# A routed FFN kernel: which earlier additions a tile's scatter-addition waits for, and where its pad rows go

### What is the reference?

```python
x = x + _L0_ffn_ref(_L0_cond_ref(x, L0_cond_weights, itok_B_0_15), ...)
x = x + _L1_ffn_ref(_L1_cond_ref(x, L1_cond_A, L1_cond_B, itok_B_3_7), ...)

def _L1_ffn_ref(hidden_states, gate_w, bias, Wg, Wu, Wd, Sg, Su, Sd):   # E, TOPK = 16, 4
    scores = jax.nn.sigmoid(x @ gate_w.T) + bias
    topk_w, topk_idx = jax.lax.top_k(scores, TOPK)
    topk_w = topk_w / (jnp.sum(topk_w, axis=-1, keepdims=True) + 1e-20)
    cw = jnp.sum(jax.nn.one_hot(topk_idx, E, dtype=x.dtype) * topk_w[..., None], axis=1)
    g = jnp.einsum('th,eih->eti', x, Wg)
    u = jnp.einsum('th,eih->eti', x, Wu)
    z = jax.nn.silu(g) * u
    zw = z * cw.T[:, :, None]
    out = jnp.einsum('eti,ehi->th', zw, Wd)
    out = out + jax.nn.silu(x @ Sg.T) * (x @ Su.T) @ Sd.T
    return out.reshape(orig_shape)
```

### What does the change do?

Two indirect DMAs for each of two blocks of tiles fetch the first and the last row of every tile of `q_rows`. TensorE turns the token numbers of these rows into two lines, and VectorE makes `shares` of them: for each tile and each distance d of 1 to 3, 16 if the tile's range of tokens meets that of the tile d before, else 0. An addition waits for each of the last three by its own entry. Pad rows carry a 1 in their last column, and the pads of tile t go to block t modulo 4 behind the tokens.

```diff
-PADS = (1 + U) * P
+
+A_COL, W_COL, T_COL, PAD_COL = range(R, R + 4)
+
+PADS = FLIGHT * P
+
+BLOCKS = ((0, P), (P, NS - P))
...
+EDGES_AT = 2
...
-        tiles = sb("tiles", [3, NS], I32)
-        tile_e, tile_row, tile_new = (tiles[n:n + 1, :] for n in range(3))
+        tiles = sb("tiles", [2, NS], I32)
+        tile_e, tile_row = (tiles[n:n + 1, :] for n in range(2))
+
+
+        edge_i = sb("edge_i", [P, 2, 2], U32)
+        edge = sb("edge", [P, 2, 2, ROW])
+        span = sb("span", [1, 2, FLIGHT - 1 + NS])
+        meets = sb("meets", [1, 2, NS])
+
+        shares = sb("shares", [1, FLIGHT - 1, NS], I32)
...
+        edge_ps = R1[0:1, :].rearrange("p (h n) -> p h n", h=2)
...
-            fill(pad_row[:, :, T_COL], pattern=[[P, U]], base=TOK + P, channel_multiplier=1)\
-                .then_inc(s["pad_ready"], 1)
+            fill(pad_row[:, :, T_COL], pattern=[[0, U]], base=TOK, channel_multiplier=1).then_inc(s["pad_ready"], 1)
+            pool.memset(pad_row[:, :, PAD_COL], 1.0).then_inc(s["pad_ready"], 1)
+            pool.memset(pad_big[:, :, PAD_COL], 1.0).then_inc(s["pad_ready"], 1)
...
-            pool.wait_ge(s["tables"], 1)
+
+            pool.wait_ge(s["edge_ready"], 2)
+            pool.wait_ge(s["spare_out"], 16 * SPARE)
+            for p in range(U):
+                pool.wait_ge(scat[p], 16 * K1 * (NT // U))
+            for n, (_, size) in enumerate(BLOCKS):
+                for h in range(2):
+                    pool.indirect_dma_start(
+                        out=edge[0:size, n, h, :], out_offset=None, in_=q_rows,
+                        in_offset=bass.IndirectOffsetOnAxis(ap=edge_i[0:size, n, h:h + 1], axis=0))\
+                        .then_inc(s["edge_in"], 16)
+
+            pool.wait_ge(s["shares"], FLIGHT - 1)
...
             def add_step(u, p):
                 t = V * u + p
-                if late(u, p, V, 1):
-                    new = pool.value_load(tile_new[:, bass.ds(t, 1)], min_val=0, max_val=16)
-
+
+                shared = [pool.value_load(shares[:, d - 1, bass.ds(t, 1)], min_val=0, max_val=16)
+                          for d in range(1, FLIGHT) if late(u, p, V, d)]
                 for d in range(1, FLIGHT + 1):
                     v, w = back(u, p, d, V)
                     if late(u, p, V, d):
-                        pool.wait_ge(added[w], adds(v) + (new if d < FLIGHT else 16))
+                        pool.wait_ge(added[w], adds(v) + (shared[d - 1] if d < FLIGHT else 16))
...
+                if isinstance(u, int) and V * u + p == EDGES_AT:
+                    pe.wait_ge(s["edge_in"], 16 * 4)
+                    for h in range(2):
+                        for n, (begin, size) in enumerate(BLOCKS):
+                            last = pe.transpose(edge_ps[:, h, begin:begin + size], edge[0:size, n, h, T_COL:T_COL + 1],
+                                                ident[0:size, 0:size])
+                    last.then_inc(s["edge_mm"], 1)
                 v, w = back(u, p, 2, V)
                 if live(v, w, V, NS):
                     t = V * v + w
                     pe.wait_ge(s["z_lo"], t + 1)
                     if late(v, w, V, U):
                         pe.wait_ge(s["y_ready"], t - U + 1)
+                    elif t == U - 1:
+                        pe.wait_ge(s["span_ready"], 2)
...
-            dve.tensor_scalar(tab[:, :, 2], ts[:, 2, :], 0.0, 16.0, ALU.is_equal, ALU.mult)\
-                .then_inc(s["tab_ready"], 1)
+            dve.wait_ge(s["tab_ready"], 1)
+            dve.tensor_copy(edge_i[:, :, 0], tab[:, :, 1]).then_inc(s["edge_ready"], 1)
+            dve.tensor_scalar(edge_i[:, :, 1], tab[:, :, 1], float(P - 1), None, ALU.add)\
+                .then_inc(s["edge_ready"], 1)
...
-                    dve.tensor_copy(tok_i[:, w:w + 1], row_t[:, w, T_COL:T_COL + 1])\
-                        .then_inc(s["tok_ready"], 1)
+                    dve.scalar_tensor_tensor(
+                        out=tok_i[:, w:w + 1], in0=row_t[:, w, PAD_COL:PAD_COL + 1], scalar=float(w % FLIGHT * P),
+                        in1=row_t[:, w, T_COL:T_COL + 1], op0=ALU.mult, op1=ALU.add).then_inc(s["tok_ready"], 1)
...
+                if isinstance(u, int) and V * u + p == EDGES_AT:
+
+                    dve.wait_ge(s["edge_mm"], 1)
+                    dve.tensor_copy(span[:, 0, FLIGHT - 1:], edge_ps[:, 0, 0:NS]).then_inc(s["span_ready"], 1)
+                    dve.tensor_scalar(span[:, 1, FLIGHT - 1:], edge_ps[:, 1, 0:NS], float(TOK - 1), None, ALU.min)\
+                        .then_inc(s["span_ready"], 1)
+                if isinstance(u, int) and EDGES_AT < V * u + p < EDGES_AT + FLIGHT:
+
+                    d = V * u + p - EDGES_AT
+                    here, then = (slice(FLIGHT - 1 - k, FLIGHT - 1 - k + NS) for k in (0, d))
+                    dve.wait_ge(s["span_ready"], 2)
+                    if d > 1:
+                        dve.wait_ge(s["shares"], d - 1)
+                    dve.tensor_tensor(meets[:, 0, :], span[:, 0, then], span[:, 1, here], ALU.is_le)\
+                        .then_inc(s["span_step"], 1)
+                    dve.tensor_tensor(meets[:, 1, :], span[:, 0, here], span[:, 1, then], ALU.is_le)\
+                        .then_inc(s["span_step"], 1)
+                    dve.wait_ge(s["span_step"], 2 * d)
+                    dve.scalar_tensor_tensor(out=shares[:, d - 1, :], in0=meets[:, 0, :], scalar=16.0,
+                                             in1=meets[:, 1, :], op0=ALU.mult, op1=ALU.mult)\
+                        .then_inc(s["shares"], 1)
```

More of the change, by code:

```diff
@@ L35 @@
 ROW = R + 4
-A_COL, W_COL, T_COL = R, R + 1, R + 2
-PADS = (1 + U) * P
+A_COL, W_COL, T_COL, PAD_COL = range(R, R + 4)
+PADS = FLIGHT * P
+BLOCKS = ((0, P), (P, NS - P))
 FOLDS = [E1, *range(E1)]
@@ L90, in adaln_ffn_kernel @@
         ts = sb("ts", [P, 4, 2])
-        tab = sb("tab", [P, 2, 3])
+        tab = sb("tab", [P, 2, 2])
         m_tile = sb("m_tile", [P, 2, GU])
@@ L193, in adaln_ffn_kernel @@
             "rank_done", "row_step", "rows_ready", "m_mm", "m_ready", "t_step", "tab_ready", "tab_mm", "tables",
+            "edge_ready", "edge_in", "edge_mm", "span_ready", "span_step", "shares",
             "sgu_mm", "tanh", "szz", "sz", "sz_hi", "sz_lo", "sy_mm", "o1_ready",
@@ L292, in _ @@
                 if step == 1:
-                    sp.wait_ge(s["pad_ready"], 2)
+                    sp.wait_ge(s["pad_ready"], 4)
                 if 1 <= step <= 4:
@@ L421, in _ @@
             pool.memset(zero_tile[:, :], 0.0).then_inc(s["made"], 1)
+            pool.memset(span[:, 0, 0:FLIGHT - 1], float(2 * TOK)).then_inc(s["made"], 1)
+            pool.memset(span[:, 1, 0:FLIGHT - 1], -1.0).then_inc(s["made"], 1)
             pool.iota(pad_i[:, :], pattern=[[1, PAD_RUN]], base=0, channel_multiplier=PAD_RUN).then_inc(s["made"], 1)
@@ L424, in _ @@
             fill(iota_t[:, :], pattern=[[P, 2]], base=0, channel_multiplier=1).then_inc(s["consts"], 1)
-            pool.wait_ge(s["made"], 8)
+            pool.wait_ge(s["made"], 10)
             fill(head[:, :, T_COL - R], pattern=[[P, NT]], base=0, channel_multiplier=1).then_inc(s["consts"], 1)
-            fill(pad_row[:, :, T_COL], pattern=[[P, U]], base=TOK + P, channel_multiplier=1)\
-                .then_inc(s["pad_ready"], 1)
+            fill(pad_row[:, :, T_COL], pattern=[[0, U]], base=TOK, channel_multiplier=1).then_inc(s["pad_ready"], 1)
+            pool.memset(pad_row[:, :, PAD_COL], 1.0).then_inc(s["pad_ready"], 1)
+            pool.memset(pad_big[:, :, PAD_COL], 1.0).then_inc(s["pad_ready"], 1)
             for step in range(NT + 6):
@@ L823, in _ @@
             shared_down(NT - 2)
-            pe.wait_ge(s["tab_ready"], 2)
+            pe.wait_ge(s["tab_ready"], 1)
             for n in range(2):
-                last = pe.transpose(HR[0:3, n * P:(n + 1) * P], tab[:, n, :], ident[:, :])
+                last = pe.transpose(HR[0:2, n * P:(n + 1) * P], tab[:, n, :], ident[:, :])
             last.then_inc(s["tab_mm"], 1)
@@ L938, in later_inputs @@
                 dve.tensor_copy(lb0_hi[:, :], lb0_sb[:, :]).then_inc(s["lb0_split"], 1)
-                dve.wait_ge(s["made"], 8)
+                dve.wait_ge(s["made"], 10)
                 dve.tensor_scalar(pad_j[:, :], pad_i[:, :], P - 1, None, ALU.bitwise_and).then_inc(s["pad_and"], 1)
@@ L1184, in _ @@
                                      op0=ALU.mult, op1=ALU.add).then_inc(s["tab_ready"], 1)
-            dve.tensor_scalar(tab[:, :, 2], ts[:, 2, :], 0.0, 16.0, ALU.is_equal, ALU.mult)\
-                .then_inc(s["tab_ready"], 1)
+            dve.wait_ge(s["tab_ready"], 1)
+            dve.tensor_copy(edge_i[:, :, 0], tab[:, :, 1]).then_inc(s["edge_ready"], 1)
+            dve.tensor_scalar(edge_i[:, :, 1], tab[:, :, 1], float(P - 1), None, ALU.add)\
+                .then_inc(s["edge_ready"], 1)
             shared_low(NT - 2)
             dve.wait_ge(s["tab_mm"], 1)
-            dve.tensor_copy(tiles[:, :], HR[0:3, 0:NS]).then_inc(s["tables"], 1)
```

(1 more changed line is left out.)

### What does the profiler show before the change?

How to read it: one execution, slowest core, us unless ns; L and a number is a source line. 1 busy time by engine, 2 the same in 40 slices (tenths; PEclk the granted TensorE clock), 3 DMA queues, 4 the chain that set the end, 5 groups by cost and what they waited for, 6 DMA issues and landing times.

```text
span 772.4 us, 19550 instructions
## 1 busy us (share of the span) xinstructions
PE 725.3 (94%) x4299; PEld 614.6 (80%) x4300; DVE 481.7 (62%) x1863; ACT 347.3 (45%) x965; POOL 457.1 (59%) x398
## 2 busy tenths in 40 slices
PE   7899999999999999999969998999999999999990
PEld 6688797888879788887538887888888888888880
DVE  4376676767667576657629755666666666666650
ACT  3232233323323233222129755666666666666560
POOL 6441864766557575554706638687746686864584
PEclk9899999999999999999989999999999999999995
DMA  6684431514323133138725749899868998996696
GB/s 204 228 291 158 122 115 49 156 40 144 114 76 125 34 116 114 38 123 273 272 73 61 100 52 136 111 139 138 107 80 101 124 125 111 134 112 84 79 139 86
DMA packets 67604, 94.35 MB, mean 122 GB/s; under 512 B 30432, under 2 KB 33120, under 8 KB 65376
## 3 DMA queue, kind: packets, MB, share of 16 engines
q0 software_dynamic: 26224, 40.65, 38.9%
q1 hardware_dynamic: 41328, 53.08, 22.6%
HBM read 39.63 MB, written 54.07 MB: 121 GB/s over the span
## 4 chain that ended last, share of the span: by engine, by line
PE 70%; DMA 14%; DVE 5%; issue 4%; ACT 3%; POOLq 2%; SPq 1%; POOL 0%; DVEq 0%; ACTq 0%
PE bank L638 67%; DMA out<-y_sb,tok_i 12%; PE bank L691 1%; PE bank L855 1%; POOLq L456 1%; DMA xt<-in_x 1%; DMA wrow<-in_cond_w,cond_row 1%; DVE z_lo L893 1%; DVE wd_lo L893 1%; DVE x L1051 1%; DMA row_t<-q_rows 0%; DVE z L1062 0%; ACT m_all L484 0%; DVE sg L1057 0%; ACT x1T L504 0%
## 5 line engine op out<-in xcount | busy, mean ns | idle before, releaser
L465 POOL DMA_INDIRECT out<-y_sb,tok_i x143 | 234.0, 1636 | 147.8 <-issue 62.0
L404 POOL DMA_INDIRECT q_rows<-rows,slot_i x128 | 126.5, 988 | 127.4 <-issue 108.3
L638 PEld LDWEIGHTS bank<-qxT,m_tile 128*128 128x128 f32 x1144 | 148.7, 192 | 23.2 <-issue 12.9
L638 PE MATMUL bank<-qxT,m_tile 128*128 128x128 f32 x1144 | 152.6, 276 | 5.4 <-ACT qxT L606 2.8
L630 ACT ACTIVATE y_sb<-bank,row_t 128x512 f32<-128x512 f32 x143 | 98.4, 688 | 94.5 <-PE bank L638 83.9
L638 PE MATMUL bank<-wd_hi,z_hi 128*128 x286 | 124.6, 436 | 0.0
L638 PE MATMUL bank<-wd_lo,z_hi 128*128 x286 | 112.9, 395 | 0.0
L638 PE MATMUL bank<-wd_hi,z_lo 128*128 x286 | 111.6, 390 | 0.0
L1203 DVE TENSOR_TENSOR z<-sg,bank 128x256 f32<-128x256 f32 x143 | 60.1, 420 | 50.5 <-ACT sg L594 50.1
L893 DVE TENSOR_TENSOR z_lo<-z,z_hi 128x256 fp32r<-128x256 f32 x175 | 75.2, 430 | 8.4 <-ACT z_hi L516 8.4
L594 ACT ACTIVATE sg<-bank 128x256 f32<-128x256 f32 x143 | 55.0, 385 | 31.8 <-PE bank L638 27.9
(11 more groups left out here) (159 smaller groups left out, 1377.6 us busy)
## 6 DMA issues: line engine op xcount, KB each, us to landing
stage<-in_gate_up SPq DMA_DIRECT2D x17, 1024.0 KB, 7.5
xt<-in_x SPq DMA_DIRECT2D x32, 256.0 KB, 2.9
out<-x SPq DMA_DIRECT2D x32, 256.0 KB, 3.3
wd_raw<-in_down SPq DMA_DIRECT2D x16, 512.0 KB, 6.1
q_rows<-pad_big SPq DMA_DIRECT2D x16, 330.0 KB, 5.0
row_t<-q_rows SPq DMA_DIRECT2D x143, 10.0 KB, 3.9
out<-y_sb,tok_i POOLq DMA_INDIRECT x143, 5.6
q_rows<-rows,slot_i POOLq DMA_INDIRECT x128, 2.9
```

The lines of the kernel that those rows point to most:

```text
L404: pool.indirect_dma_start(out=q_rows, out_offset=bass.IndirectOffsetOnAxis(ap=slot_i[:, t % U, k:k + 1], axis=0), in_=rows[:, t % U, k, :] ...
L465: pool.indirect_dma_start(out=out, out_offset=bass.IndirectOffsetOnAxis(ap=tok_i[:, p:p + 1], axis=0), in_=y_sb[:, p, :], in_offset=None, ...
L638: return pe.matmul(o, lhsT, rhs, start=start, stop=stop)
```

### How fast was the old version?

| | before |
|---|---|
| median of 3 runs | 770.68 us (770.33 to 771.88) |
| profiled execution, its own time | 774.25 us |
| its span | 772.4 us |
| TensorE matmul (PE) busy | 725.3 us, 94% |
| VectorE (DVE) busy | 481.7 us, 62% |
| GpSimd (POOL) busy | 457.1 us, 59% |
| ScalarE (ACT) busy | 347.3 us, 45% |

### What was predicted before the run?

GpSimd's queue was to bound the expert stage: first addition 418.3, plus 142 x 2.8 = 397.6, plus 7.4 to the end, less 1.7, gives 821.6; remaining stalls add 16, about 838. Predicted 836 us, range 790 to 862.

### Did it help?

Run time went up by 14.1%.

| | before | after |
|---|---|---|
| median | 770.5 us (769.9 to 771.88, 4 runs) | 879.38 us (875.94 to 882.03, 4 runs) |
| ratio, 95% interval | | 1.1408 (1.1365 to 1.145): slower |
| profiled execution, its own time | 774.25 us | 879.5 us |
| its span | 772.4 us | 877.6 us |

What follows compares the result with a forecast made beforehand.

Steps and rivals of the forecast that it cites:

- What bounds the stage: Expert stage from 411 us on: TensorE, 2.39 us a tile, sets the pace before; GpSimd's serial queue, 2.8 us, after.
- The time of one turn: GpSimd's queue, one addition to the next: 1.53 us with one load, two more loads make 2.7, taken as 2.8.
- the 142 intervals of the sum: Scatter-additions after the first, paced by GpSimd's queue: 142 x 2.8 = 397.6 us.
- The first addition: Start of GpSimd's additions: waits for the third share, three tile steps later, 411.1 + 7.2 = 418.3 us.
- The stalls: Sixteen late additions: six stalls go for certain; half of ten at one-tile experts stay, 3.2 us each, 16 more.
- the removed stalls: Six stalls between experts of several tiles, the last included: were that all, the end comes 8 to 10 us earlier.
- the case in which the queue keeps below TensorE's pace: GpSimd's queue overlaps loads or stays below 2.39 us a tile; TensorE stays the bound: about 762 us; faster 0.18.

### Why was the prediction right in its direction and wrong in its size?

The main cause of the measured 109 us is the two further register loads ahead of each addition. Put alone into the kernel before, they made it 887.2 us (one run), beside 772.7 for that kernel itself; with the three values merged into one load, the changed kernel took 779.1 us instead of 879.4.

**What bounds the stage.** The prediction had TensorE at 2.39 us a tile as the bound before, and GpSimd's serial queue as the bound after. That held: the chain of waits of the changed kernel shows loads, register steps, waits and the issue of the addition back to back, 3.02 us from one issue to the next in the stretch read, and TensorE's busy share fell from 94% to 87%. None of the queue's instructions overlaps another in the trace, while the first load of a turn runs beside an addition already under way: one went from 603.91 to 604.36 us, with the addition on the engine from 604.05. The Trainium skill, in "Perfetto Trace Analysis", Sequencer Loop, has the sequencer push engine instructions into a queue and start control instructions in its microcode. With that the trace agrees.

**The time of one turn: the step that failed.** The prediction took 1.53 us for a turn with one load and 0.6 for each further one, 2.73 in all, and rounded to 2.8. Measured, the mean over the 136 additions that did not have to wait for the one before is 3.05 us. Over the 142 intervals of the sum this term was 36 us too small, and that is nearly all of the 38 us by which a forecast of 839.3 us for the span missed the measured 877.6. The 1.53 us came from one short turn of the chain; averaged over the turns of the changed kernel, every term was larger. The first load of a turn, issued as the addition before starts, took 0.41 us on average, against 0.29 for the second and third. A further load with its register steps and gaps took 0.63 us, not 0.6. The issue of the addition took 0.56 on average instead of 0.52. The waits took 0.48 instead of 0.40. Once in eight additions the loop's end adds some 0.4 us: the spacing there is 3.42 us on average against 2.9 to 3.2 elsewhere. What was not seen in the diff: each of the three loads has its own address. Three loads of one and the same entry in the kernel before needed 538 register steps and left 2.96 us between additions; the changed kernel has 791 and 3.08.

The forecast range of 790 to 862 us did not hold 879: with the other terms as they were, its upper end allows a turn of 2.98 us. The median of 0.43 us for a load in the kernel before was there to be read, 0.14 more than the shortest; it was allowed for with 0.07 us of rounding for the whole turn. A bound that repeats 142 times deserves the mean of many turns and not a single one: 0.1 us in it is 14 us of the result.

**The first addition.** It was forecast at 418.3 us and measured at 421.2.

**The stalls.** In the kernel before, sixteen additions, each the first of an expert or of the spare tiles, start 5.6 to 7.0 us after the one before, as they wait for it to land. The prediction said that six of these stalls go for certain and half of the ten at experts of one tile stay. Six of the sixteen stayed in the changed kernel, at 452.9 to 470.5 us and at 629.1 and 635.0. Each is about 5.8 us from the addition before, 2.8 more than an ordinary one, so 17 us against the 16 forecast. The other four of the ten, near the end of the stage, went as well, so by the kernel's own reckoning their token ranges do not meet there. Narrower waits thus did what they are for. Ten stalls fewer at 2.8 us are some 28 us, turns longer by 0.12 us some 16 us (both estimates from these spacings); the changed kernel, at 879.4 us, is 8 us faster than the kernel before with three loads (887.2, one run), in spite of its later start.

**The gain that was to be had.** The prediction put the removed stalls at 8 to 10 us, were they all, and 762 us on the case in which the queue keeps below TensorE's pace. The first came, the second did not. With the three values merged into one load the last addition started 2.4 us after the last result instead of 12.2. But that kernel took 779.1 us beside 772.7, because its last result came later, by 11.4 us in the executions traced. A late start costs time by itself: holding the first addition of the kernel before back from 411.1 to 419.0 us, and changing nothing else, cost 5.3 us. Near 450 us four additions of small experts follow one another slowly; with the late start fewer of the eight result buffers are free by then, ScalarE waited 15.0 us for landed additions instead of 7.0, and TensorE stood for 8.6 us instead of 2.8. The one-load kernel, whose first addition started at 419.3, stood for 10.5 us there. Its merged waits also add four stalls that the changed kernel does not have (ten instead of six), two of them in this stretch; how the rest of the 11.4 us divides between them and the start was not tried.

### What carries over to other kernels?

Count what a queue does for one round of the loop (loads, register steps, waits, issue) and hold it against the pace of the engine that bounds the stage: no busy share contains it, and a turn that was hidden becomes the bound at once when it passes that pace. A finer condition for a wait was worth here only the waits at the end of the stage and those that fill the buffers; its price is paid in every round. Condensing the conditions into one value per round took the cost from 109 us to 6 here, and still gave no gain: such a value also has to be ready before the first use.

### What did the runs show of the hardware that was not expected?

A register load from SBUF by GpSimd's queue took at least 0.28 us, and 0.29 in most cases. The first one of a turn took longer. From two loads on it was the longer the shorter the turn: 0.69 us on average with two loads, 0.47 with three, 0.30 with four; with one, where the queue is not the bound, 0.51. So the third load made the kernel 46 us slower and the fourth 47, where the sum of a load's parts (about 0.56 us in 126 rounds) gives some 70 each; these three kernels were run once each. The second cost 69 us, but its price cannot be compared, as TensorE was still the bound with one load. Why the first load is stretched was not settled; it starts together with the addition before it, and with four loads, where the additions are furthest apart, it hardly was. An addition of 128 rows of 2 KB landed 4.7 us after its start at the median in the changed kernel and 5.6 us in the kernel before, where additions follow each other at 1.86 us in a backlog; in the changed kernel one that had to wait for the one before started 5.6 to 6.0 us after it.
